# Gated delta attention on 8 cores: Gram rows grouped by chunk of 32 tokens, mixing matrices turned by a VectorE block transpose instead of a trip through DRAM

## What was changed

The partitions of the solve are ordered by (chunk of sequence modulo 4, half and head) instead of by (head, sequence), so that a VectorE transpose of 32x32 blocks turns each block of 32 pairs by 32 rows into rows on partitions. The fold matmuls, the stores and loads of `gram` and the load of `beta` follow that order; each load becomes four smaller ones, and two of the last four are issued by GpSimd. The trip of `m_bh` through DRAM goes away, and so does the clearing of `bd`. `bd` becomes a ring of four steps' matrices, filled on ScalarE by two masked copies per step. The second piece of `m_bh` ends at row 4 instead of 8, and `WARM` is 18 instead of 26.

```diff
-    WARM = 26
+    WARM = 18
-    FINAL = ((T // 2, T), (T // 4, T // 2), (0, T // 4))
+    FINAL = ((T // 2, T), (4, T // 2), (0, 4))
-    bd = m.sb("bd", [P, H * NT, P])
+    mixing = m.sb("mixing", [P, 4 * K8, T])
+    bd = m.sb("bd", [P, 16, 2, T])
@@ solve
-        dve.wait_ge(s_ar, 16 * LOADS)
+        dve.wait_ge(s_ar, 16 * (LOADS * GB - 2))
+        dve.wait_ge(s_ar_pool, 16 * 2)
+        dve.wait_ge(s_mix, len(FINAL))
+        dve.transpose(mixing[:, :, :].rearrange("p n t -> p t n"),
+                      m_bh.rearrange("p s t -> p t s")).then_inc(s_mixing, 1)
-    def place_mixing(eng, i, groups):
-        first, end = FINAL[i]
-        for b4 in groups:
-            eng.dma_start(bd[T * b4 + first:T * b4 + end, :, T * b4:T * b4 + T],
-                          m_dram[b4:P:GB, first:end, :].rearrange("n s t -> s n t")).then_inc(s_bd, 16)
+    def store_grams(eng, e):
+        for b4 in range(GB):
+            first = T * b4 + 8 * e
+            eng.dma_start(g_dram[first:first + 8, :, :].rearrange("n s c -> s n c"),
+                          g_sb[T * b4:T * b4 + T, e % 2, :, :]).then_inc(s_gw[e], 16)
+    def load_grams(eng, e, chunks, done):
+        eng.wait_ge(s_gw[e], 16 * GB)
+        for b4 in chunks:
+            first = T * b4 + 8 * e
+            eng.dma_start(a_bh[first:first + 8, :, :, :].rearrange("n s a t -> n (s a t)"),
+                          g_dram[first:first + 8, :, :].rearrange("n s c -> n (s c)")).then_inc(done, 16)
@@ sync
-            for i, (first, end) in enumerate(FINAL):
-                sp.wait_ge(s_mix, i + 1)
-                sp.dma_start(m_dram[:, first:end, :].rearrange("r s t -> r (s t)"),
-                             m_bh[:, first:end, :].rearrange("r s t -> r (s t)")).then_inc(s_mw[i], 16)
-                sp.wait_ge(s_mw[i], 16)
-                place_mixing(sp, i, range(GB if i < len(FINAL) - 1 else 2))
+                store_grams(sp, e)
+                load_grams(sp, e, range(GB if e < LOADS - 1 else 2), s_ar)
@@ gpsimd
-            pool.memset(bd[:, :, :], 0.0).then_inc(s_cleared, 1)
+            load_grams(pool, LOADS - 1, range(2, GB), s_ar_pool)
@@ tensor
-                for o8 in range(2):
-                    pe.wait_ge(s_half, 4 * k + 2 * o8 + 2)
-                    j = 2 * (k % 2) + o8
-                    pe.matmul(banks[32 * j:32 * j + 32, GSUM, :], fold,
-                              pairs[:, k % 2, 2 * o8:2 * o8 + 2, :].rearrange("p q c -> p (q c)"),
+                pe.wait_ge(s_half, 4 * k + 4)
+                for b4 in range(GB):
+                    mm = pe.matmul(banks[T * b4:T * b4 + T, GSUM, N * (k % 2):N * (k % 2) + N], fold,
+                                   pairs[:, k % 2, :, 2 * T * b4:2 * T * b4 + 2 * T], start=True, stop=True)
-                        pe.wait_ge(s_bd, 16 * GB * len(FINAL))
+                    pe.wait_ge(s_bd, k + 1)
@@ scalar
+            def place_mixing(k):
+                if k == 0:
+                    act.wait_ge(s_mixing, 1)
+                wait(act, s_o, k - 3)
+                for g in range(2):
+                    ins = act.activation(bd[:, 4 * (k % 4):4 * (k % 4) + 4, g, :], mixing[:, 4 * k:4 * k + 4, :], ACT.Copy,
+                                         scale=chunk[:, g:g + 1])
+                ins.then_inc(s_bd, 1)
                 if s == OUT_STEP:
-                    act.wait_ge(s_mw[-1], 16)
-                    place_mixing(act, len(FINAL) - 1, range(2, GB))
+                    place_mixing(0)
                 for k in past(LAG_O):
                     act.copy(zT[:, k % 4, :] ...).then_inc(s_raw, 1)
+                    if k + 1 < K8:
+                        place_mixing(k + 1)
```

More of the change, by code:

```diff
@@ L33 @@
 PART_STEPS = 6
-MASKS = 7 + 4 + 3 + 4
+MASKS = 7 + 5 + 3 + 4
 PARTS = 3 * 32
@@ L784, in __init__ @@
         self.amask = m.sb("amask", [P, self.HALF])
+        self.chunk = m.sb("chunk", [P, 2])
         self.parity = m.sb("parity", [P, 2])
@@ L848, in pool_masks @@
         pool.wait_ge(s_masks, n + 3)
+        pool.tensor_tensor(self.chunk[:, :], self.amask[:, 0:HALF:2], self.amask[:, 1:HALF:2], ALU.add).then_inc(s_masks, 1)
         pool.tensor_tensor(self.parity[:, :], self.amask[:, 0:2], self.amask[:, 2:4], ALU.add).then_inc(s_masks, 1)
-        n += 4
+        n += 5
         for part in range(3):
@@ L876, in delta_attention @@
     LOADS = 4
-    ROWS = P // LOADS
     SCALE = float(DH) ** -0.5
@@ L883, in delta_attention @@
     g_dram = nc.dram_tensor("gram", (P, T, 2 * T), F32, kind="Internal").ap()
-    m_dram = nc.dram_tensor("mixing", (P, T, T), F32, kind="Internal").ap()
     banks = m.ps("banks", [P, 8, 512])
@@ L896, in delta_attention @@
     wqk, wf1, wf2, wb, cols, taps = (early.wq, early.wk), early.wf1, early.wf2, early.wb, early.cols, early.taps
-    parity, spread, diag, half_col, eps6, neg1 = (
-        early.parity, early.spread, early.diag, early.half_col, early.eps6, early.neg1)
+    chunk, parity, spread, diag, half_col, eps6, neg1 = (
+        early.chunk, early.parity, early.spread, early.diag, early.half_col, early.eps6, early.neg1)
     fold = diag[:, 0, :]
@@ L920, in delta_attention @@
     pairs = m.sb("pairs", [P, 2, 4, TB // 2])
-    g_sb = m.sb("g", [P, 2, TB])
+    g_sb = m.sb("g", [P, 2, 8, 2 * T])
     a_bh = m.sb("a_bh", [P, T, 2, T])
     m_bh = E[:, 0, :, :, :].rearrange("p q f c -> p (q f c)").rearrange("p (s t) -> p s t", t=T)
-    bd = m.sb("bd", [P, H * NT, P])
+    mixing = m.sb("mixing", [P, 4 * K8, T])
+    bd = m.sb("bd", [P, 16, 2, T])
     pick = E[0:2 * NG, 1, :, :, :].rearrange("p q f c -> p (q f c)")[:, 0:2 * NG * T]
@@ L947, in delta_attention @@
         m.sem(n) for n in ("abc", "E", "gram", "prod", "half", "gsum", "gev", "ssq"))
-    s_ar = m.sem("ar")
+    s_ar, s_ar_pool = m.sem("ar"), m.sem("ar_pool")
     s_gw = [m.sem(f"gw{i}") for i in range(LOADS)]
-    s_mw = [m.sem(f"mw{i}") for i in range(3)]
     s_adram = [m.sem(f"adram{i}") for i in range(3)]
-    s_cleared = m.sem("cleared")
-    s_solve, s_mix, s_root, s_bd = (m.sem(n) for n in ("solve", "mix", "root", "bd"))
+    s_solve, s_mix, s_root, s_mixing, s_bd = (m.sem(n) for n in ("solve", "mix", "root", "mixing", "bd"))
     s_pv, s_pg, s_tap3v, s_tapv, s_vs, s_vT, s_v, s_sg = (
@@ L1012, in add_halves @@
     def add_halves(pool, k, q):
-        wait(pool, s_gsum, 2 * (k - 1) if k > 1 else 0)
+        wait(pool, s_gsum, k - 1 if k > 1 else 0)
         pool.wait_ge(s_prod, 4 * k + q + 1)
@@ L1093, in _ @@
             sp.wait_ge(s_made, BT)
-            sp.dma_start(beta[:, :], bt[:, :]).then_inc(s_beta, 16)
+            for b4 in range(GB):
+                sp.dma_start(beta[T * b4:T * b4 + T, :],
+                             bt[:, :].rearrange("h (i j t) -> h i j t", i=2, j=GB)[:, :, b4, :]).then_inc(s_beta, 16)
             for part in range(3):
@@ L1252, in sum_halves @@
             def sum_halves(k):
-                for o8 in range(2):
-                    pe.wait_ge(s_half, 4 * k + 2 * o8 + 2)
-                    if k % 2 == 0 and o8 == 0:
-                        wait(pe, s_gev, k // 2)
-                    j = 2 * (k % 2) + o8
-                    pe.matmul(banks[32 * j:32 * j + 32, GSUM, :], fold,
-                              pairs[:, k % 2, 2 * o8:2 * o8 + 2, :].rearrange("p q c -> p (q c)"),
-                              start=True, stop=True).then_inc(s_gsum, 1)
+                pe.wait_ge(s_half, 4 * k + 4)
+                if k % 2 == 0:
+                    wait(pe, s_gev, k // 2)
+                for b4 in range(GB):
+                    mm = pe.matmul(banks[T * b4:T * b4 + T, GSUM, N * (k % 2):N * (k % 2) + N], fold,
+                                   pairs[:, k % 2, :, 2 * T * b4:2 * T * b4 + 2 * T], start=True, stop=True)
+                mm.then_inc(s_gsum, 1)
             def value(k):
@@ L1308, in _ @@
                     if k == 0:
-                        pe.wait_ge(s_gev, K8 // 2)
+                        pe.wait_ge(s_gev, LOADS)
                     wait(pe, s_den, k)
@@ L1366, in _ @@
                                 mm = pe.matmul(banks[64 * h:64 * h + 64, OUT + r, 64 * t:64 * t + 64],
-                                               v_sb[half, k, t, 64 * h:64 * h + 64], bd[half, 4 * k + t, half],
+                                               v_sb[half, k, t, 64 * h:64 * h + 64], bd[half, 4 * (k % 4) + t, :, :].rearrange("p g t -> p (g t)"),
                                                start=True, stop=True)
@@ L1394, in gram_out @@
                     e = k // 2
-                    act.wait_ge(s_gsum, 2 * k + 2)
+                    act.wait_ge(s_gsum, k + 1)
                     if e > 1:
-                        act.wait_ge(s_gw[e - 2], 16 * 4)
-                    act.copy(g_sb[:, e % 2, :], banks[:, GSUM, :]).then_inc(s_gev, 1)
+                        act.wait_ge(s_gw[e - 2], 16 * GB)
+                    act.copy(g_sb[:, e % 2, :, :].rearrange("p n c -> p (n c)"), banks[:, GSUM, :]).then_inc(s_gev, 1)
             def last_taps(k, j):
```

(2 more changed lines are left out.)

## The computation

```python
x = x + xattn(layernorm(x), ctx_1024, ...)
# _L0_attn_ref: H=16 heads, DK=DV=128, T=32 tokens
q, k, v = silu(conv(h @ Wq)), silu(conv(h @ Wk)), silu(conv(h @ Wv))
q = l2norm(q) * SCALE; k = l2norm(k)
g = -exp(A_log) * softplus(h @ Wf1 @ Wf2 + dt_bias);  beta = sigmoid(h @ Wb)
def step(S, inp):                       # scan over the 32 tokens
    S = S * exp(gt)
    delta = bt * (vt - einsum('bhk,bhkv->bhv', kt, S))
    S = S + kt[..., None] * delta[:, :, None, :]
    return S, einsum('bhk,bhkv->bhv', qt, S)
y = o * silu(h @ Wg + bg)
x = x + (y * rsqrt(mean(y * y) + EPS) * norm_w) @ Wo
x = x + ffn(layernorm(x))               # int8 inputs, ternary weights, w1, w2, w3
```

## The kernel as it stood

| What | us |
|---|---|
| median of 3 runs (374.39 to 376.44) | 374.54 |
| the profiled execution | 374.82 |
| its span on the slowest core | 373.1 |
| TensorE / VectorE / ScalarE / GpSimd busy | 316.9 / 242.9 / 197.8 / 148.5 |
| starts of the 8 output steps on TensorE | 320.07, 322.00, 324.54, 330.71, 334.23, 337.14, 340.05, 342.96 |
| the last load of `a_bh` issued; median time of such a load to landing | 273.90; 3.1 |
| the first operation of the solve, VectorE | 277.87, behind convolutions without a gap |
| clearing of `bd` on GpSimd (128x4096), at 197.45 | 3.51 |
| first operation of the feed-forward stage | 351.30 |

### Its profile

One profiled execution on the slowest core, in us unless ns is written; L12 is line 12 of the kernel. 1 busy time (PEld: TensorE's weight loads), 2 busy tenths in 40 slices (PEclk: granted clock), 3 DMA queues, 4 the chain that ended last, 5 costly groups with the idle time before them and its releaser, 6 DMA issues. The chain is left out here.

```text
span 373.1 us, 7823 instructions; the slowest of 8 cores (368.4 to 373.1 us)
## 1 busy us (share of the span) xinstructions
PE 316.9 (85%) x2993; PEld 207.3 (56%) x2994; DVE 242.9 (65%) x594; ACT 197.8 (53%) x409; POOL 148.5 (40%) x252
## 2 busy tenths in 40 slices
PE   0999899989999997999897979998897766499545
PEld 0434674546464453747676757776586652378322
DVE  0555218696565876660479859999789696046875
ACT  1356656767795982453059746874373440233052
POOL 6533970245811121240217546679614000357301
PEclk9999999999999998999998789999998999569966
DMA  7999820440000005300006970120220012000000
GB/s 154 309 286 275 197 96 1 123 119 0 2 0 1 3 0 135 90 1 2 0 6 169 272 278 21 42 45 19 58 59 0 0 47 55 16 3 4 0 3 28
DMA packets 21582, 27.20 MB, mean 73 GB/s; under 512 B 10152, under 2 KB 18600, under 8 KB 19880
## 3 DMA queue, kind: packets, MB, share of 16 engines
q1 hardware_dynamic: 21016, 26.63, 26.3%
q10 hardware_dynamic: 528, 0.07, 0.1%
HBM read 24.64 MB, written 2.03 MB: 72 GB/s over the span
## 5 line engine op out<-in xcount | busy, mean ns | idle before, releaser
L433 PE MATMUL xa_wide<-xa_wk,xa_ctxT 128*128 128x512 f32 x128 | 63.3, 623 | 9.8 <-DMA xa_wk<-in_L_xattn_Wk 9.5
L523 ACT ACTIVATE xa_sq<-xa_wide 128x1024 f32<-128x1024 f32 (+1 forms) x38 | 38.7, 1022 | 25.2 <-PE xa_wide L433 24.0
L591 DVE TENSOR_REDUCE xa_ssk<-xa_sq 128x8 f32<-128x1024 f32 x32 | 38.8, 1213 | 5.3 <-ACT xa_sq L523 5.3
L433 PEld LDWEIGHTS xa_wide<-xa_wk,xa_ctxT 128*128 128x128 f32 x128 | 23.1, 198 | 30.4 <-issue 29.0
L1212 PE MATMUL da_banks<-da_xnT,da_wvg 128*128 128x256 f32 x128 | 31.6, 396 | 7.0 <-ACT dw_wq L1475 5.1
L1212 PEld LDWEIGHTS da_banks<-da_xnT,da_wvg 128*128 128x128 f32 x128 | 24.2, 197 | 12.0 <-ACT dw_wq L1475 5.8
L1172 POOL TENSOR_TENSOR da_pairs<-da_pairs,dw_wq 128x512 f32<-128x512 f32 x8 | 10.2, 1272 | 46.1 <-ACT da_pairs L1483 46.1
L623 DVE CUSTOM_DVE_ANT_0 xa_ssb<-xa_scores,xa_rkb 128x257 f32<-128x257 f32 x32 | 13.6, 424 | 22.2 <-issue 15.6
L1523 DVE SCALAR_TENSOR_TENSOR da_kq<-da_banks,dw_taps,da_kq 128x240 f32<-128x240 f32 (+2 forms) x68 | 26.2, 451 | 0.0
L1545 DVE TENSOR_TENSOR da_prod<-da_banks,da_E 128x512 f32<-128x512 f32 x32 | 20.7, 681 | 7.5 <-PE da_banks L1237 7.1
L1016 POOL TENSOR_TENSOR da_pairs<-da_prod 128x256 f32<-128x256 f32 x32 | 22.8, 730 | 6.3 <-DVE da_prod L1545 6.0
(11 more groups left out here) (276 smaller groups left out, 702.4 us busy)
## 6 DMA issues: line engine op xcount, KB each, us to landing
dw_wk<-in_L_xattn_Wq SPq DMA_DIRECT2D x1, 2048.0 KB, 15.6
xa_wo<-in_L_xattn_Wo SPq DMA_DIRECT2D x1, 2048.0 KB, 25.8
dw_wq<-in_L_attn_Wq SPq DMA_DIRECT2D x1, 2048.0 KB, 13.4
dw_wk<-in_L_attn_Wk SPq DMA_DIRECT2D x1, 2048.0 KB, 10.1
da_wo<-in_L_attn_Wo SPq DMA_DIRECT2D x1, 2048.0 KB, 12.9
da_wvg<-in_L_attn_Wv SPq DMA_DIRECT2D x1, 2048.0 KB, 19.3
da_wvg<-in_L_attn_Wg SPq DMA_DIRECT2D x1, 2048.0 KB, 21.5
dw_wk<-in_L_ffn_w_T SPq DMA_DIRECT2D x2, 704.0 KB, 6.9
```

The costliest lines, as they stand in the source:

```text
L433: mm = pe.matmul(out, ctxT[:, use[1], i * P:(i + 1) * P], wk[:, cols], start=True, stop=True)
L523: act.activation(sq[0:rows, n % 2, :], values, ACT.Square).then_inc(s_sq, 1)
L591: dve.tensor_reduce(dst[:, 8 * half:8 * half + 8], sq[0:rows, n % 2, :].rearrange("p (h d) -> p h d", d=DH), AX.X, ALU.add).then_inc(s_red, 1)
```

## A guess before measuring

The prediction took a chain to bound the kernel: VectorE ends the solve, the last piece goes through DRAM, then output steps begin. Terms -3.3 - 2 + 0.7 + 0.4 = -4.2 us gave 370.3 us, range 366.5 to 373.5.

## Measured

Change in run time: +0.86%.

The changed kernel takes 379.04 us (median of 9 runs, 377.03 to 402.58), the kernel before 375.78 us beside it (median of 9, 372.65 to 399.18). The ratio is 1.0086 with an interval of 1.0050 to 1.0122: it is slower, by about 3.2 us. The highest execution of each kernel, far above the rest, fell in a slower state of the chip and is left out of the ratio. The profiled execution took 380.13 us, with a span of 378.4 us on the slowest core; the spans of the cores lie between 371.5 and 378.4 us.

A forecast was written before the change was run, and what follows sets the result against it.

The forecast's parts named there:

- an earlier output step 0: Solve to output handover: with the DRAM trip replaced by transpose and copies, the first output step starts near 316.8, 3.3 us earlier.
- TensorE's clock: First four output steps, slowed by the clock at 0.50: they lose 2.6 us or somewhat more, 2 us counted as won.
- added copies: Output step 1: its masked copies stand behind ScalarE's copy of step 0, costing 0.7 us; later ones fit into idle time.
- later loads: Before the solve: the last Gram-row load is split, half on GpSimd, with under 1 us of slack; 0.4 us lost.
- the DRAM trip: Between solve and output: the last piece goes to DRAM and back, 5.4 us in which every engine stands idle.
- the risk of a fall ahead of the warm-up: TensorE's gap before the dummy matmuls grows from 1.25 to about 4 us, so the clock may fall for part of them.
- a later and shorter warm-up: Ahead of output step 0: waits for a piece ending near 312.2; 18 matmuls of 0.23 us fill time to about 316.3.
- the fold matmuls and the missing clearing of `bd`: Fold matmuls and the clearing of `bd`: both counted as nothing in the sum.
- The prediction's way to the other side: Warm-up at 0.46 us per matmul ends near 320.4, solve 1 us later, copies 0.7 us: about 375.5 us; no own chance.

## Afterwards

### Why the prediction was wrong

The forecast was 370.3 us, 4.2 us faster, from four terms: 3.3 us for an earlier output step 0, 2 us for TensorE's clock, less 0.7 us for added copies and 0.4 us for later loads. The kernel measured 1.0086 of the one before (1.0050 to 1.0122), about 3.2 us slower. The main cause is that removing the DRAM trip saved 1.8 us, while two things that the change brought with it cost more: the solve begins late and runs longer (2.0 and 0.8 us), because each load of Gram rows was split in four, and TensorE's clock falls a second time, on the heavy output steps (1.9 us). The numbers are medians of the eight cores.

1. **That the DRAM trip was on the path and would go: right, but mis-sized.** From the last scaled piece to the first output step it took 5.78 us before and 4.02 us after. The block transpose of 1024 elements per partition was put at 1.3 us, from an elementwise operation, and takes 2.04 us on the slowest core. The two copies at 0.7 us measured 0.69 us. The dummy matmuls, put at 0.23 us each, ran at 1.2 GHz for most of their time on that core, since TensorE had idled for 4.07 us ahead of them; 18 took 6.45 us and ended 1.3 us after the data was ready. On three other cores the gap was 2.37 us, and step 0 came 3.67 us after the last piece. With no dummy matmuls at all the stretch measured 3.13 to 3.18 us, 2.6 us less than before.

2. **That 2 us of slow output steps would be won by the clock: the step that failed most.** The prediction saw the risk of a fall ahead of the warm-up but took for granted that a clock that had risen would stay. It did not: in steps 0 to 2 TensorE waits for ScalarE and GpSimd and is busy for 2.60 us of 5.40, and the clock falls again. On seven of eight cores step 3 to 4 took 5.31 us, where it had taken 2.94 to 3.52 us on all eight before. The full clock that the light steps had in its place was worth little: without dummy matmuls, all of them at half the clock, step 0 to 1 took 2.42 us against 1.99, and step 1 to 2 took 2.54 us at either. With dummy matmuls in the gaps of steps 0 to 2 the clock stayed at 1.00, the stage took 28.22 us on all eight cores in place of 32.61, and the kernel measured 0.9931 of the one before (0.9897 to 0.9966). This shows that the second fall comes with those gaps. It also gives an estimate of what the low clock costs in this stage: 32.61 less 28.22, 4.4 us, in the changed kernel, and 30.72 less 28.22, 2.5 us, in the one before. So the 2 us were there to be won, had the clock held. The Trainium skill, TensorE: Matmul & The Clock Gate, section "A second HAM failure mode: psum-queue depth-cycling", reports a kernel of bf16 matmuls that cycle through PSUM banks, in which short idle spells between groups of matmuls make the clock oscillate between its two levels. This trace agrees so far that the clock fell although no gap in those steps was longer than 1.30 us; it fell once there, without oscillating.

3. **That a later and shorter warm-up would do.** The prediction had 18 dummy matmuls behind a later piece of the result fill the time. With the 26 dummy matmuls and the three pieces of the kernel before put back into the change, the clock fell only once from the warm-up on, on both profiled cores that never stood at 0.81. Over five executions the median span of a core at a mean granted clock of 0.90 or more was then 369.20 us, against 373.05 with the late warm-up (and all loads on SyncE, which changed nothing by itself), 370.80 with none and 369.95 for the kernel before, all on one chip. So the late warm-up was worse than none, and the early one about made up for the late solve. Its stage took 29.98 us on one profiled core and 32.71 on the other, and the number of dummies and the pieces went back together, so why it does better is not shown.

4. **That later loads would cost 0.4 us, by the split and GpSimd: mis-sized.** The solve started 9.78 us after the last copy in place of 7.75. With GpSimd's two loads moved to SyncE it was still 9.60 to 10.46 us. With each load split in four in the kernel before, and nothing else changed, it was 9.48 us, and the median span of a core rose from 369.7 to 372.0 us; the whole change, on the same chip, also had 372.0. So the split costs it, and what else the change won and lost cancels there. One load of 256 KB landed in 3.1 us. Of four of 64 KB the last is issued 1.0 to 1.25 us after the first, and the solve starts 3.7 to 5.4 us after that, so the last one also takes longer to land than the single large one did; on the slowest core the two loads that GpSimd issued took 2.4 and 4.75 us. VectorE waited 1.8 to 3.1 us for it in the changed kernel. The prediction had the slack right, 0.9 us, and set too little against it. The Trainium skill, SBUF — State Buffer, section "The DMA setup-cost knee", says that each transfer pays about 2 us that don't depend on its bytes. The stores of 64 KB, landing in a median of 1.8 to 1.9 us, agree; the last of four loads does not, and the measured 4.75 us decides. Why it lands so late was not tried.

5. **What hung on the late solve was put at nothing.** TensorE stood idle for 3.86 to 5.17 us behind the convolution that waits for the solve. Its clock then fell on all eight cores, for 6.8 us on five of them, where before it had fallen on five, for 3.4 us; on the slowest core the next eight matmuls took 3.78 us, against 1.99 at the full clock. The solve, which shares VectorE with convolutions fed by them, took 0.8 us longer to its first piece. With the split alone it took 24.27 us against 23.40, behind a gap of 3.5 to 4.0 us. That the low clock is the link is argued from this order, and not tried.

6. **That the copies would cost 0.7 us at step 1: mis-sized, and nothing in the stage.** They take 0.69 us and stand where they were expected. With both steps at half the clock they cost 0.5 us there (2.42 us against 1.93), and step 2 to 3 gives it back (5.66 against 6.16 us). That the fold matmuls and the missing clearing of `bd` count for nothing was right: up to the last copy it took 68.30 us before and 68.52 after.

The prediction's way to the other side had a cold warm-up and a later solve in it, but not the second fall; its terms (step 0 0.3 us later, 1 us, 0.7 us) add up to 376.6 us and not to the 375.5 it gave.

What stays open is how long the clock stays low once it has fallen. On another chip the changed kernel had the long low stretch on the heavy steps on only three of six cores. With the split alone one of six cores had it too, and without dummy matmuls two of six. On that other chip the changed kernel measured 379.64 us beside 379.79, since cores at a granted clock of 0.81 were the slowest in most executions of the kernel before; over the other cores the median spans were 372.0 and 369.7 us, so the loss was there as well.

### What to carry to other kernels

A latency taken out of a chain is worth what remains after the stages around it have been laid out anew: follow what starts earlier or later to the next point with little slack, here a load with 0.9 us. Cut a load into pieces only if something can use the first piece; here a consumer that waited for all of them waited 2 us longer. A warm-up can be lost if the work behind it leaves TensorE mostly idle; look for the first stretch in which TensorE is the limit, and see what clock it gets. Here dummies in gaps that other engines set kept it up, and a warm-up that came late was worse than none.

### What was not expected of the hardware

- The block transpose of 128x1024 f32 elements takes 2.02 to 2.08 us on VectorE in the changed kernel, with strides of 32 elements on both sides. That is 2.0 ns per element, where the elementwise scaling goes from 0.42 us for 256 elements to 0.69 us for 512, about 1.05 ns for each further one. The Trainium skill, Vector Engine (DVE) Microarchitecture Reference, section "3.8 The reshape front-end and per-opcode configuration", says that the 32x32 transpose is pipelined to sustain one element per cycle per lane; if the elementwise operation goes at that rate, this one reached half of it. Whether the strides or the four-byte elements make it slower was not tried.
- With the early warm-up of the kernel before, TensorE's clock fell from 2.4 to 1.2 GHz 2.2 us after output step 0, although 5.8 us of unbroken matmuls at 1.00 and only 1.9 us of idling lay ahead.
- The dummy matmuls in the light steps cost nothing: steps 0 to 1 and 1 to 2 took 1.99 and 2.54 us with them and 1.99 and 2.53 us without.
- Two cores of a die can stand at a granted clock of 0.81 while the other two never do: without dummy matmuls, cores 2 and 3 spent 134.6 and 134.9 us of the profiled execution at it, cores 0 and 1 none.
